# Another order for the tails of a first block, a PSUM bank and a set of scales in the first tile

## What was changed

In tile 0 the bank `x_ps` is lent for the groups of chunk 3 alone (35 to 37), no longer for those of chunks 3 to 5 (35 to 43). From group 38 on the groups use three banks, so groups 40 and 43 go to `x_ps`, and group 40 waits until both tails have been copied out. The second tail moves from chunk 5 to chunk 4, between groups 39 and 40 on ScalarE and on VectorE. VectorE computes the scales of down's LoRA matrices at the end of chunk 3, behind its groups, and no longer in chunk 4 ahead of them. Tiles 1 to 15 keep their order.

```diff
-        X_LENT = (at[FIRST_WITH], at[FIRST_WITH + 3])
+        X_LENT = (at[FIRST_WITH], at[FIRST_WITH + 1])
+        TAIL_AFTER = at[FIRST_WITH + 1] + 2
...
-        SCALE_DN_AB_WITH, SCALE_DN_W_WITH = 4, 8
+        SCALE_DN_AB_WITH, SCALE_DN_W_WITH = 3, 8
... ScalarE, step():
+                    if is_first(t):
+                        del extra[FIRST_WITH + 2]
...
                     if is_first(t):
-                        hi_parts(*prep_with[c])
+                        if c == FIRST_WITH + 1:
+                            hi_parts(prep_with[c][0], TAIL_AFTER)
+                            first_out(n, 1)
+                            hi_parts(TAIL_AFTER, prep_with[c][1])
+                        else:
+                            hi_parts(*prep_with[c])
... VectorE, step():
+                    if is_first(t):
+                        del extra[FIRST_WITH + 2]
...
+                        if c == SCALE_DN_W_WITH:
+                            dve.wait_ge(s_pps, G_W)
+                            nc.vector.memset(wd_st[:, :, F:FP], 0.0).then_inc(s_zero["wd"], 1)
+                            scales_w(D_SET, SQ_DW, 2, 4, s_scale["dn_w"])
+                        if c == FIRST_WITH + 1:
+                            lo_parts(prep_with[c][0], TAIL_AFTER)
+                            first_out(n, 1)
+                            x_max_own(n)
+                            lo_parts(TAIL_AFTER, prep_with[c][1])
+                        else:
+                            lo_parts(*prep_with[c])
                         if c == SCALE_DN_AB_WITH:
                             dve.wait_ge(s_sq_all, 3)
                             scales_ab(D_SET, SQ_DA, 2, s_scale["dn_ab"])
-                        if c == SCALE_DN_W_WITH:
-                            dve.wait_ge(s_pps, G_W)
-                            nc.vector.memset(wd_st[:, :, F:FP], 0.0).then_inc(s_zero["wd"], 1)
-                            scales_w(D_SET, SQ_DW, 2, 4, s_scale["dn_w"])
-                        lo_parts(*prep_with[c])
```

More of the change, by code:

```diff
@@ L1174, in step @@
                             squared(SQ_DA, SQ_DW)
-                        if c == SCALE_DN_AB_WITH:
-                            dve.wait_ge(s_sq_all, 3)
-                            scales_ab(D_SET, SQ_DA, 2, s_scale["dn_ab"])
                         if c == SCALE_DN_W_WITH:
@@ L1182, in step @@
                             scales_w(D_SET, SQ_DW, 2, 4, s_scale["dn_w"])
-                        lo_parts(*prep_with[c])
+                        if c == FIRST_WITH + 1:
[5 more added lines that the diff above has]
+                            lo_parts(*prep_with[c])
+                        if c == SCALE_DN_AB_WITH:
+                            dve.wait_ge(s_sq_all, 3)
+                            scales_ab(D_SET, SQ_DA, 2, s_scale["dn_ab"])
                 act_max_own(t)
```

## The program it belongs to

```python
# first block (L0)
xm  = x * cmask[:, :, None]
h   = gelu(einsum('bct,bch->bht', xm, W_sess[session_ids]) + b_sess[session_ids][:, :, None])
out = einsum('bht,hs->bst', h, W2) + b2[None, :, None]
x   = x + out * tmask[:, None, :]
# second block (L1); lora_add adds B[idx] @ (A[idx] @ inp) * 0.5
gate = lora_add(einsum('bnh,fh->bnf', x, W_gate), x, A_gate, B_gate)
up   = lora_add(einsum('bnh,fh->bnf', x, W_up),   x, A_up,   B_up)
act  = silu(gate) * up
x    = x + lora_add(einsum('bnf,hf->bnh', act, W_down), act, A_down, B_down)
```

## Baseline

| | before |
|---|---|
| median of 3 runs | 999.39 us (998.72 to 1001.07) |
| the profiled execution's own time | 1000.37 us |
| its span | 998.6 us |
| TensorE matmul busy (PE) | 944.5 us, 95% of the span |
| VectorE busy (DVE) | 545.0 us, 55% |
| ScalarE busy (ACT) | 288.4 us, 29% |
| GpSimd busy (POOL) | 246.1 us, 25% |
| mean granted clock of TensorE | 0.989 |
| chain of waits that ended last | PE 85%, DVE 6%, ACT 3%, issue 3%, DMA 3% |

### One profiled run, no edit

One profiled execution on the slowest core, in us unless ns is written; L12 is line 12 of the kernel. 1 busy time (PEld: TensorE's weight loads), 2 busy tenths in 40 slices (PEclk: granted clock), 3 DMA queues, 4 the chain that ended last, 5 costly groups with the idle time before them and its releaser, 6 DMA issues.

```text
span 998.6 us, 21735 instructions
## 1 busy us (share of the span) xinstructions
PE 944.5 (95%) x8600; PEld 712.6 (71%) x8600; DVE 545.0 (55%) x1227; ACT 288.4 (29%) x513; POOL 246.1 (25%) x480
## 2 busy tenths in 40 slices
PE   2787789999999999999999999999999999999998
PEld 2555675868777696868777686868687786868684
DVE  5876674645546273646546372746465463736343
ACT  3754452323223131323222231213232231312211
POOL 1220025132231414032321414040323214140110
PEclk9999899999999999999999999999999999999999
DMA  9850323121031313021111313031211213131000
GB/s 215 320 169 1 135 80 119 29 78 48 18 108 25 112 23 114 22 83 54 56 60 26 111 25 113 22 114 23 82 54 34 83 25 112 25 111 23 28 7 22
DMA packets 61984, 72.58 MB, mean 73 GB/s; under 512 B 39729, under 2 KB 43002, under 8 KB 61882
## 3 DMA queue, kind: packets, MB, share of 16 engines
q1 hardware_dynamic: 54186, 42.86, 14.7%
q0 software_dynamic: 7168, 28.32, 8.6%
q10 hardware_dynamic: 528, 0.00, 0.0%
HBM read 50.98 MB, written 11.80 MB: 63 GB/s over the span
## 4 chain that ended last, share of the span: by engine, by line
PE 85%; DVE 6%; ACT 3%; issue 3%; DMA 3%; SPq 1%; POOL 0%; ACTq 0%; DVEq 0%; POOLq 0%
PE gu_ps L1315 42%; PE d_ps L1337 23%; PE gu_ps L1327 7%; PE o_ps L1371 2%; DMA xT<-x_split_late 2%; PE h_ps L1270 2%; PE h_ps L1260 2%; PE d_ps L1342 1%; PE h_ps L1286 1%; DVE sq_own L931 1%; PE o_ps L1372 1%; PE d_ps L1243 1%; DMA b_gu<-b_up_tab,idx 1%; PE h_ps L1296 1%; PE h_ps L1287 1%
## 5 line engine op out<-in xcount | busy, mean ns | idle before, releaser
L1315 PE MATMUL gu_ps<-xT,w_gu 128*128 128x256 f16 x4224 | 495.1, 274 | 0.5 <-DVE w_gu L983 0.5
L1315 PEld LDWEIGHTS gu_ps<-xT,w_gu 128*128 128x128 f16 x4224 | 408.4, 98 | 77.0 <-issue 22.3
L1337 PE MATMUL d_ps<-dn,act_t 128*128 128x512 f16 x1056 | 240.1, 381 | 2.0 <-DVE dn L983 2.0
L764 ACT ACTIVATE th<-gu_ps,u_gu 128x256 f32<-128x256 f32 x176 | 81.1, 469 | 433.8 <-PE gu_ps L1327 433.7
L1337 PEld LDWEIGHTS d_ps<-dn,act_t 128*128 128x128 f16 x1056 | 101.9, 98 | 117.6 <-ACT dn L689 2.2
L1064 DVE SCALAR_TENSOR_TENSOR silu<-th,gu_ps 128x256 f32<-128x256 f32 x176 | 73.4, 417 | 187.0 <-ACT th L764 185.0
L1327 PE MATMUL gu_ps<-tT,b_gu 128*128 128x128 f16 x1408 | 107.4, 219 | 2.1 <-DMA b_gu<-b_up_tab,idx 2.1
L1327 PEld LDWEIGHTS gu_ps<-tT,b_gu 128*128 128x128 f16 x1408 | 93.3, 98 | 6.3 <-issue 2.3
L1067 DVE SCALAR_TENSOR_TENSOR act<-gu_ps,u_gu,silu 128x256 f32<-128x256 f32 x176 | 85.2, 484 | 6.2
L1105 DVE SCALAR_TENSOR_TENSOR o_tile<-d_ps,a_exp,x 128x512 f32<-128x512 f32 x32 | 24.0, 750 | 102.3 <-PE d_ps L1342 102.3
L1054 DVE TENSOR_REDUCE a_max<-act 128x1 f32<-128x256 f32 x176 | 73.1, 415 | 3.3
(11 more groups left out here) (196 smaller groups left out, 921.5 us busy)
## 6 DMA issues: line engine op xcount, KB each, us to landing
x<-in_x SPq DMA_DIRECT2D x32, 256.0 KB, 4.3
out<-o_tile SPq DMA_DIRECT2D x32, 256.0 KB, 2.6
b_up_tab<-bg_out SPq DMA_DIRECT2D x8, 352.0 KB, 3.0
wgu_st<-in_L_cond_W_down SPq DMA_DIRECT2D x2, 1376.0 KB, 7.1
wgu_st<-in_L_cond_W_gate SPq DMA_DIRECT2D x1, 2560.0 KB, 11.9
wgu_st<-in_L_cond_W_up SPq DMA_DIRECT2D x1, 2560.0 KB, 11.3
dn<-in_L_cond_A_down SPq DMA_DIRECT2D x1, 1376.0 KB, 6.4
w_gu<-in_L_cond_B_gate SPq DMA_DIRECT2D x2, 640.0 KB
```

What stands on the lines that cost most here:

```text
L764: nc.scalar.activation(th[:, (t.par + c) % 2, :], gu_ps[(t.par + c) % 2][:, 0, :], ACT.Tanh, scale=u_gu[t.par][:, 0:1].bitcast(F32)).then_ ...
L1315: nc.tensor.matmul(bank[:, g, :], w_gu[:, h, i, columns(g)], xT[t.par][:, j, h, :], start=g + h + k == 0, stop=False)
L1337: nc.tensor.matmul(d_ps[s][:, :], act_t[:, i, c, s * P:(s + 1) * P], w_dn[:, c, j, :], start=first and k == 0, stop=False)
```

## A guess before measuring

TensorE was taken to bound the kernel. Gains of 2.5, 2.4 and 3.3 us put chunk 6 8.2 us sooner; some tenths taken back leave 7.7 us, so 991.7 us, range 989.3 to 995.3.

## Measured

Faster: a run takes 0.83% less time than it did.

| | before | after |
|---|---|---|
| median | 999.49 us (998.72 to 1001.07, 4 runs) | 991.27 us (990.67 to 992.46, 4 runs) |
| ratio to before | | 0.9917, 95% interval 0.9900 to 0.9934 |
| the profiled execution's own time | 1000.37 us | 990.67 us |
| its span | 998.6 us | 988.8 us |
| PE busy | 944.5 us | 939.9 us |

The mean clock is no help here: it is lower after, though the kernel is faster.

A forecast was written before the change was run, and what follows sets the result against it.

The forecast's parts named there:

- the third group of chunk 4 will wait only for the second tail's copy: Tile 0, group 40: transposes from about 99.2 to 99.8, chunk 5 then and not at 102.36; about 2.5 us gained.
- the wait of 3.73 us goes, but for 0.4: Before group 43, after chunk 5: it waits only for group 40's lo part, ready about 103.4; about 3.3 us go.
- chunk 5 will run at full clock, worth 2.4 us: Tile 0, chunk 5's 24 matmuls: full clock after 2.2 us idle, 2.4 us gained; if the clock stays low, 994.1 us.
- some tenths that ScalarE and VectorE were to take back in chunks 6 and 7: Behind chunk 6's start: ScalarE and VectorE queues, with x's split and six groups, take back some tenths of the lead.
- the scales' move frees VectorE where TensorE waits: Scales go to the end of chunk 3, where VectorE has 3 us with nothing to do during TensorE's chunk 4.
- nothing later is fixed in time: After tile 0's chunks: W_down's load moves forward too, and the rest, bound by TensorE, keeps the lead.
- The way to the other side: Group behind both tails delays chunk 5, clock falls there and twice more, 2.4 us each; about 1002 us; slower 0.03.

The follow-up runs named there:

- both waits filled: The changed kernel with idle f32 matmuls in two TensorE waits: six in the 3.15 us before group 37, four in the 2.21 us before group 40; 989.83 us, ratio 0.9903.

## Looking back

### Why the prediction was right, but for the clock

The forecast was 991.7 us with 989.3 to 995.3; measured were 991.27 us against 999.49, a ratio of 0.9917 (0.9900 to 0.9934).

**Main cause.** In tile 0 TensorE stood still twice for VectorE: 4.30 us before the third group of chunk 4 and 3.73 us before the last group of chunk 5. The change left 2.21 us of the first and nothing of the second: 5.8 us of waiting gone, in a span (tile 1's hidden products to chunk 6, 28.78 us before and 21.55 after) that shrank by 7.2 us. The rest is 1.2 us of less time at low clock in the matmuls of chunks 4 and 5 (the transposes of the groups just ahead of each took 1.72 us together in both kernels), and 0.2 us of small pieces. In the profiled execution a further microsecond came that no run ties to the change: two waits for loads of x, 0.54 us at the end of tile 1 and 0.4 us near 861 us, were gone.

**Step: the third group of chunk 4 will wait only for the second tail's copy.** Right. The forecast had its transposes from 99.2 to 99.8 and chunk 5 at 99.8; they ran at 98.37 and chunk 5 at 99.00, nearly all of the difference being the 0.77 us by which this execution was ahead before the change acts. Gained up to chunk 5 were 2.6 us, forecast 2.5.

**Step: the wait of 3.73 us goes, but for 0.4.** Right in kind, a little small. The wait was forecast to shrink by 3.3 us; all of it went, as the lo part needed ended at 102.45 and the group came at 104.45. With the bank lent for three chunks as before, and the rest changed, 1.41 us of this wait stayed, the first wait was 2.80 us, and chunk 6 started 2.05 us later.

**Step: chunk 5 will run at full clock, worth 2.4 us. This step failed.** The clock was expected to fall after 4.3 us of idleness and not after 2.2. It fell after 2.21 us too: 0.50 from 99 to 101 us, and the 24 matmuls took 4.29 us where 2.62 were forecast and 5.01 measured before. The term is 0.7 us. With four idle matmuls in that wait the same 24 took 2.62 us at a clock of 1.00, and so they did with both waits filled; in none of the six kernels without a fill were they under 3.67. So keeping TensorE at work in the wait is enough for full clock, in two traces out of two. Rows against this step stood in the trace of the kernel before: a wait of 2.06 us ahead of 65.76 was followed by a clock of 0.50 from 67 to 69 us, and one of 1.96 us ahead of tile 0's down product by 0.50 from 152 to 154.

What hid the miss of 1.7 us is a sum of small gains that weren't in the forecast. They are 0.6 us around the second wait (all 3.73 us went, and the transposes behind it took 0.44 us and not 0.63); some tenths that ScalarE and VectorE were to take back in chunks 6 and 7 and did not (8.0 us ahead at chunk 6, 7.98 at chunk 8); and the 0.54 and 0.4 us of the two waits for loads of x. That the median came out 0.4 us from the forecast is in so far luck. Chunk 4 added nothing: its matmuls took 3.79 us and not 4.28, but the transposes just ahead of them took 1.09 and not 0.63, as the low clock began earlier. That is chance. In seven kernels whose TensorE work is alike up to there, with the same 3.15 us wait ahead, the 24 matmuls of chunk 4 took 3.67, 3.79, 4.11, 4.28, 4.87, 4.92 and 5.04 us. The Trainium skill, "TensorE: Matmul & The Clock Gate", Part 1, calls the number of slow matmuls at a kernel's start "run-variable", since the activity monitor runs freely and its phase at the start differs. These seven numbers, from the middle of a kernel, agree with it.

**Step: the scales' move frees VectorE where TensorE waits.** Right about where they stood, and not needed in the end. Moved alone they made the kernel faster by 2.9 us (997.78 against 1000.66 us in the same rounds; ratio 0.9971, 0.9956 to 0.9986) and the first wait shorter by 1.49. Put back while the tail and the bank stayed changed, they cost nothing: 990.75 us, and the distance to chunk 6 was 21.58 us against 21.55. With three banks the third group no longer waits for a lo part, so what stands ahead of lo parts doesn't count there.

**The three parts are not a sum.** The distance from tile 1's hidden products to chunk 6 is taken here without the pieces that the clock stretches: the 24 matmuls of chunks 4 and 5 and the transposes of the third groups of chunks 3 and 4. It was 17.8 us before; scales alone took off 1.5, the tail alone 2.3, tail and scales 3.8, tail and bank 6.0, all three 6.0. Tail and scales add up; with the bank the scales add nothing. So the tail's place together with the bank makes the gain; the bank alone could not be tried, since the third group of chunk 4 would wait for a tail that stands behind work waiting for that group.

**Step: nothing later is fixed in time.** Right for this gain. The lead of 8.0 us at chunk 6 was 8.04 at tile 0's down product and 9.0 at the last tile's; the 1.0 us more is the two waits for loads of x. It isn't right without end. With both waits of TensorE filled, chunk 6 started 3.3 us sooner still, but 0.83 us of idleness came up ahead of tile 2's hidden products, and only 2.0 us were left at the last tile. That wait ended when the load of x had landed (issued at 159.85, 5.7 us to landing, products at 165.62). In all eight traces the load landed 8.8 to 9.3 us after GpSimd's second gather of B's rows had started; whether the gathers hold it up was not tried.

**The way to the other side**, a low clock in three stretches and something fixed, did not happen. The low clock of chunk 5 cost its matmuls 1.7 us over full clock, in place of 2.4. Its figure of 1002 us has no sum behind it: two further stretches at 2.4 us each, with all other gains taken back, give 999.4 + 4.8 = 1004.2.

### What to carry to other kernels

When several engines turn over a few buffers in program order, write down for each use of a buffer what it waits for and what stands ahead of that in the releasing engine's queue. A move pays by the wait that ends last, so test the parts together as well as alone: here eight small operations were worth 1.5 us alone and nothing beside the third bank. Don't count a shorter idle stretch as a full clock unless a row at that length of idleness shows one, and search the whole trace for such rows: here two of them, at 1.96 and 2.06 us, spoke against it, and the term came to 0.7 us in place of 2.4. Or fill the stretch with idle matmuls and measure.

### What was not expected of the hardware

- The granted clock fell to 0.50 after a wait of only 2.21 us (changed kernel, 0.50 from 99 to 101 us), when TensorE had been busy for 1.17 of the 3 us before 98. In the kernel before, a wait of 3.73 us ahead of 112.42 was followed by chunk 6 at 2.62 us. Tile 0's down product came after a wait of 1.96 us in all eight traces: its 22 matmuls took 6.6 us in five and 4.91 us in three. The idle stretch just ahead doesn't by itself say whether the clock falls.
- After the same 3.15 us wait the low clock cost the following 24 matmuls anything from 1.05 us (3.67) to 2.42 us (5.04) over their 2.62.
- The load of x ahead of tile 2's hidden products landed 4.7 to 6.8 us after its issue, but 8.8 to 9.3 us after GpSimd's second gather of B's rows had started, in eight traces.
- Two unrelated places moved the profiled span by 0.8 us each between two executions: a low clock near 67 us, and the time from the last output operation to the end, 3.69 against 2.92 us.
